# Moving the tile loads of the attention stage from ScalarE's DMA queue to SyncE's

## The chip, the cores and the metric

The kernel runs on one core of a Trainium2 chip. Its time is the device time of that core in microseconds (us), from the first to the last instruction of the program with what lies around them. The core has five engines with a stream of instructions each: TensorE (PE in the profile; its weight loads are PEld), VectorE (DVE), ScalarE (ACT), GpSimd (POOL) and SyncE (SP). SP computes nothing: it waits on semaphores and issues DMA transfers. ACT can issue transfers too; then the issue stands in ACT's stream, between its own arithmetic. A row of the profile writes such an issue as SPq or ACTq.

## The reference

A graph network of four layers over 2708 nodes with 512 features. Each layer is `x = layernorm(x + layer(x, adj))`. Only layer 0 is touched here, an attention of 8 heads with key size 64 under an adjacency mask:

```
adj     = max(adjacency, eye)
keys, queries, values = x @ Wks[h], x @ Wqs[h], x @ Wvs[h]
atts    = queries @ keys.T / 8 - 1e16 * (1 - adj)
atts    = softmax(atts, axis=-1)
out     = sum over heads of  atts @ values @ Wo[h]
```

Layer 1 is relu(adj @ x @ W.T + b), layer 2 an edge attention over x @ edge_w, and layer 3 the relu of a degree-normalized adjacency product. All is float32 on the outside; inside, each operand is split into a high and a low float16 half.

## The kernel before

**Tiles.** The 2708 rows (padded to 2816) make T = 22 tiles of 128 query rows. The layers run one after the other, each as a projection and then a stage over the tiles. The change lies in `attention`, the stage of layer 0, which takes the span from about 219 to 1390 us.

**One unit.** For each tile and each of 8 heads (176 units) the kernel does: scores q·k in three pieces of PSUM (PE, `scores`); mask and running maximum (DVE, `mask`, `largest`); exp (ACT, `exp`); then the probabilities must be transposed, keys to the partitions, before PE multiplies them by the values. The columns 0 to 1535 (`FAR`, two pieces of 1024 and 512) are split into float16 halves (`part`, by POOL and ACT) and transposed by DMA: four `dma_start_transpose` for each unit, issued by SP (line 570), high and low half of each piece. Columns 1536 to 2707 (`near`) are transposed by PE and split by ACT and DVE. `products` on PE multiplies far and near parts by the values (line 661).

**Software pipeline.** Every engine runs the same loop of steps, a step being one head h of a tile t. In step (t, h) PE computes scores of unit i, ACT's exp, POOL's split and SP's transposes belong to unit i-1, PE's transposes (`turn`) to unit i-2, and PE's `far_products` and `near_products` to unit i-3. Buffers of the probabilities are two deep. Each engine's stream is in program order and engines meet in semaphores alone: SP waits for `part_high` and `part_low` (the split is done) and `far_used` (PE has read the buffer, line 568); PE waits for `far_ready` (the transposes have landed, line 670). At h = 5 and 6 PE also turns and projects the finished tile, at h = 6 SP stores it (`norm.store`, line 439). Tiles 3 to 20 are a loop of two tiles in its body; the others are written out.

**The loads.** The next tile's inputs are fetched by `loads` (line 720), called at the end of each step of ACT: at h = 0 to 3 the adjacency in four parts (`ADJ_PARTS`, three of 768 columns and one of 404, line 555), at h = 4 and 5 the two halves of q (line 550), at h = 7 the residual rows (line 735). POOL turns each adjacency part into a bias at h = 2, 3, 5, 5 (`BIAS_STEPS`, line 593). For tile 0 SP loads them ahead of its loop.

Of the kernel before, what the change touches and what calls it, by code (L numbers as in the profile page):

```python
# [23 lines left out]
P = 128  # L24
# [3 lines left out]
KD = 64  # L28
T = -(-N // P)
# [22 lines left out]
def wait_apart(eng, sem, value, met):  # L52


    if not isinstance(value, int):
        value = eng.to_reg(value)
    eng.wait_ge(met, 1)  # L57
    eng.wait_ge(sem, value)  # L58
# [91 lines left out]
def after(m, u):  # L150

    return (m, 1) if u == 0 else (m + 1, 0)
# [221 lines left out]
def before(m, u):  # L374

    return (m, 0) if u == 1 else (m - 1, 1)


def is_tile(m, u, t):

    return isinstance(m, int) and 2 * m + u == t
# [72 lines left out]
ADJ_PARTS = [(c, min(6 * P, N - c)) for c in range(0, N, 6 * P)]  # L454
# [5 lines left out]
def attention(nc, layer, x_rows, out_rows, q_rows, adj_rows, kk, vv, wo, ident):  # L460
# [5 lines left out]
    with ExitStack() as ctx:  # L466
        s = Scope(nc, ctx, "att", layer)
        adj = s.sb("adj", [P, 2, NP])
        off_diag = s.sb("off_diag", [P, P])
        xres = s.sb("xres", [P, D])  # L470
        q = s.sb("q", [P, 2, 2, 2, J, P], F16)
# [10 lines left out]
        norm = Norm(s, outs=1)  # L482
# [4 lines left out]
        adj_loaded = [[s.sem(f"adj_loaded{n}{u}") for u in range(2)] for n in range(len(ADJ_PARTS))]  # L487
        q_loaded = [s.sem(f"q_loaded{u}") for u in range(2)]
        xres_loaded = s.sem("xres_loaded")
# [5 lines left out]
        slot_free = s.sem("slot_free")  # L495
# [16 lines left out]
        misc_free = s.sem("misc_free")  # L512
# [3 lines left out]
        PER_TILE = NC * H  # L516

        def all_steps(eng, step):


            def tile(m, u):
                for h in range(H):
                    if is_tile(m, u, 0):
                        step(m, u, h, lambda back: h >= back)
                    elif is_tile(m, u, T):
                        step(m, u, h, lambda back: h < back)
                    else:
                        step(m, u, h, lambda _back: True)

            for t in range(3):  # L530
                tile(t // 2, t % 2)
            pairs(eng, 3, T - 1, tile)
            tile(T // 2 - 1, 1)
            tile(T // 2, 0)

        def unit(m, u, h, back):


            m, u = (m, u) if h >= back else before(m, u)
            h = (h - back) % H  # L540
            t = 2 * m + u
            return t * H + h, t, u, h, t * (H // 2) + h // 2

        def early(i, count):

            return isinstance(i, int) and i < count

        def load_q(queue, t, u, half):

            queue.dma_start(q[half * KD:half * KD + KD, u, :, :, :, :].rearrange("p e a j r -> p e (a j r)"),  # L550
                            q_rows[bass.ds(t * P, P), :].rearrange("(e p) n -> p e n", e=2)).then_inc(q_loaded[u], 16)

        def load_adj(queue, u, t, n):
            lo, width = ADJ_PARTS[n]
            queue.dma_start(adj[:, u, lo:lo + width], adj_rows[bass.ds(t * P, P), lo:lo + width]) \
                .then_inc(adj_loaded[n][u], 16)

        @block.sync
        def _(sp):
            def step(m, u, h, on):  # L560
                if on(1):
                    i, _t, _u, h1, same = unit(m, u, h, 1)
                    v = h1 % 2
                    for a, made in enumerate((part_high, part_low)):
                        for c, (lo, width) in enumerate(FAR):
                            k = slice(lo // P, (lo + width) // P)
                            if not early(i, 2):
                                wait_apart(sp, far_used[c], i - 1, pad_clear)
                            wait_apart(sp, made[c], i + 1, pad_clear)
                            sp.dma_start_transpose(far[a][:, v, k, :], part[a][:, v, lo:lo + width]) \  # L570
                                .then_inc(far_ready[c][v], 16)
                if h == 6 and not is_tile(m, u, 0):
                    norm.store(sp, out_rows, *before(m, u))

            for half in range(2):
                load_q(sp, 0, 0, half)
            for n in range(len(ADJ_PARTS)):
                load_adj(sp, 0, 0, n)
            all_steps(sp, step)
            norm.all_stored(sp)  # L580

# [135 lines left out]

        @block.scalar
        def _(act):
            def loads(m, u, h):  # L720


                t = 2 * m + u
                if not is_tile(m, u, T) and not is_tile(m, u, T - 1):
                    _m1, u1 = after(m, u)
                    if h < len(ADJ_PARTS):
                        if h == 0 and not is_tile(m, u, 0):
                            act.wait_ge(slot_free, PER_TILE * t)
                        load_adj(act, u1, t + 1, h)
                    elif h < len(ADJ_PARTS) + 2:  # L730
                        load_q(act, t + 1, u1, h - len(ADJ_PARTS))
                if h == 7 and not is_tile(m, u, T):
                    if not is_tile(m, u, 0):
                        act.wait_ge(misc_free, 2 * t)
                    act.dma_start(xres[:, :], x_rows[bass.ds(t * P, P), :]).then_inc(xres_loaded, 16)

            def exp(i, v, c):
                lo, width = PIECES[c]
                if c == 0:
                    act.wait_ge(nmax_ready, i + 1)  # L740
                nc.scalar.activation(sc[:, v, lo:lo + width], sc[:, v, lo:lo + width], ACT.Exp,  # L741
                                     bias=nmax[:, v:v + 1]).then_inc(exp_done, 1)

            def near_halves(i, v, g):
                tiles = TURN_GROUPS[g]
                w, n = P * len(tiles), tiles[0] - TK
                if g == 0 and not early(i, 2):
                    act.wait_ge(near_used, i - 1)
                act.wait_ge(turned, NT * i + g + 1)
                nc.scalar.activation(near[0][:, v, n:n + len(tiles), :],  # L750
                                     ps_t[:, g, 0:w].rearrange("p (k r) -> p k r", r=P), ACT.Copy) \
                    .then_inc(near_high[g], 1)

            def step(m, u, h, on):
                if h == 5 and not is_tile(m, u, 0):
                    act.wait_ge(misc_full, 2 * (2 * m + u) - 1)
                    nc.scalar.activation(ot[:, 0, :, :], ps_misc[:, :].rearrange("p (j r) -> p j r", j=J),
                                         ACT.Copy, scale=O_S / V_S).then_inc(misc_high, 1)
                if on(4):
                    i, _t, ou, h4, _same = unit(m, u, h, 4)  # L760
                    act.wait_ge(near_used, i + 1)
                    nc.scalar.activation(pv[:, ou, h4, :], ps_pv[:, 0:KD + 1], ACT.Copy).then_inc(pv_out, 1)
                if on(1):
                    i, _t, _u, h1, same = unit(m, u, h, 1)
                    v = h1 % 2
                    exp(i, v, 0)
                if on(2):
                    i2, _t, _u, h2, _same = unit(m, u, h, 2)
                    near_halves(i2, h2 % 2, 0)
                if on(1):  # L770
                    exp(i, v, 1)
                if on(2):
                    near_halves(i2, h2 % 2, 2)
                    near_halves(i2, h2 % 2, 1)
                if on(1):
                    lo, width = FAR[1]
                    if not early(i, 2):
                        act.wait_ge(far_ready[1][v], 32 * same)
                    act.wait_ge(exp_done, NC * i + 2)
                    nc.scalar.activation(part[0][:, v, lo:lo + width], sc[:, v, lo:lo + width], ACT.Copy) \  # L780
                        .then_inc(part_high[1], 1)
                    exp(i, v, 2)
                loads(m, u, h)

            all_steps(act, step)

        @block.vector
# [599 lines left out]
def build(nc, x, adj, adj_cols, wk, wq, wv, wo, w1, b1, w2, b2, node_w, edge_w, w3, b3, out):  # L1387
# [4 lines left out]
    with ExitStack() as outer:  # L1392
# [23 lines left out]
        with ExitStack() as ctx:  # L1416
# [4 lines left out]
            with ExitStack() as inner:  # L1421
# [15 lines left out]
                def queries(_t, u, bank):  # L1437
# [6 lines left out]
                        prefetch=[(row[:, :], vector.broadcast_to([P, D])) for row, vector in  # L1444
                                  ((b1_row, b1), (b2_row, b2), (b3_row, b3), (node_row, node_w))])
            attention(nc, s, x, x1, q_rows, adj, kk, vv, output, ident)

        with ExitStack() as ctx:
# [66 lines left out]
```

## Time and profile before

| | us |
|---|---|
| runs of the kernel | 2717.30, 2723.04, 2726.08 (median 2723.04) |
| the profiled execution's own time | 2717.3 |
| its span | 2715.5 |
| of it, attention (the window read below) | 1164 |

The profile is of one execution. Its page gives for each engine its busy time and share of the span; register, semaphore and DMA-issuing instructions are not counted as busy, so SP, which does only these, has no busy row. An engine can then be full without the page saying so. What SP does is read from the timeline of its issues, from the durations of those issues by line, and from its waits. Of a wait the profile says who waited, at which line, for which engine, how long in total, how many times, and the longest. A transfer has two durations: that of its issue (how long the issuing stream is occupied) and that from issue to landing.

### The profile page before, as it was taken

How to read it: one execution, taken by the hardware profiler on the slowest of the kernel's cores; microseconds unless marked ns; L12 is line 12 of the kernel's file. 1: busy time of each engine (PE TensorE's matmuls, PEld its weight loads, DVE VectorE, ACT ScalarE, POOL GpSimd, SP SyncE). 2: the span in 40 equal slices, each digit the busy share in tenths (PEclk: the TensorE clock that was granted, in tenths of full speed). 3: DMA queues.
4: the chain of work that ended last, by engine and by line, in shares of the span. 5: the costliest groups of instructions: out<-in, count | busy, mean ns of one | idle time of the engine just before them, and what ended most of it. 6: DMA issues, size and time to landing. Idle time of an engine off the chain costs nothing. (4 is left out here: it accounts for less than half of the span.)

```text
span 2715.5 us, 68616 instructions
## 1 busy us (share of the span) xinstructions
PE 2525.4 (93%) x25068; PEld 1572.4 (58%) x25068; DVE 1661.3 (61%) x3036; ACT 1356.6 (50%) x2024; POOL 1125.5 (41%) x946
## 2 busy tenths in 40 slices
PE   7997998999899989999969999798999999979998
PEld 6884766767667667667744444574444444434443
DVE  3446988889889889898943222455445555633222
ACT  3335777777778678777833222223342333323221
POOL 0006877778778778777830222000111111110222
PEclk9998999999999999999979999899999999989999
DMA  3118999999999999999863555313546767642554
GB/s 128 62 55 151 179 170 163 167 162 172 155 166 175 155 162 182 158 170 166 154 146 91 178 203 178 119 46 95 155 144 175 181 169 203 182 129 88 200 204 147
DMA packets 789166, 412.94 MB, mean 152 GB/s; under 512 B 701921, under 2 KB 723169, under 8 KB 780513
## 3 DMA queue, kind: packets, MB, share of 16 engines
q1 hardware_dynamic: 767648, 363.96, 59.7%
q10 hardware_dynamic: 21312, 45.90, 7.2%
q8 instruction: 171, 2.80, 0.4%
q14 instruction: 35, 0.28, 0.0%
HBM read 201.15 MB, written 38.44 MB: 88 GB/s over the span
## 5 line engine op out<-in xcount | busy, mean ns | idle before, releaser
L741 ACT ACTIVATE att_scores<-att_scores,att_nmax 128x1024 f32<-128x1024 f32 x528 | 551.6, 1045 | 150.1 <-DVE att_nmax L807 147.7
L600 POOL TENSOR_TENSOR att_part_low<-att_scores,att_part_high 128x1024 f16<-128x1024 f32 x352 | 574.2, 1651 | 62.7 <-ACT att_part_high L780 52.4
L797 DVE CUSTOM_DVE_ANT_0 att_scores<-att_slots,att_adj 128x1024 f32<-128x1024 f32 x528 | 573.1, 1086 | 39.4 <-PE att_slots L641 35.6
L641 PE MATMUL att_slots<-l_kk,att_q 128*128 128x512 f16 x2112 | 483.8, 363 | 62.7 <-issue 41.4
L1343 PE MATMUL a_ps<-l_y,a_adj 128*128 128x512 f16 (+1 forms) x1936 | 430.1, 381 | 9.0 <-DVE a_adj L1357 4.7
L823 DVE TENSOR_TENSOR att_near_low<-att_ps_t,att_near_high 128x512 f16<-128x512 f32 x528 | 314.5, 596 | 37.0 <-ACT att_near_high L750 36.2
L641 PEld LDWEIGHTS att_slots<-l_kk,att_q 128*128 128x128 f16 x2112 | 190.3, 99 | 247.0 <-issue 62.6
L750 ACT ACTIVATE att_near_high<-att_ps_t 128x512 f16<-128x512 f32 x528 | 255.5, 519 | 155.7 <-PE att_ps_t L652 154.1
L1343 PEld LDWEIGHTS a_ps<-l_y,a_adj 128*128 128x128 f16 (+1 forms) x1936 | 182.7, 98 | 256.5 <-issue 40.7
L1088 PE MATMUL edge_ps_o<-l_sup,edge_pt_high 128*128 128x512 f16 x968 | 288.0, 379 | 0.0
L652 PE MATMUL att_ps_t<-all_ident,att_scores 128*128 128x128 f32 x1760 | 259.4, 279 | 12.5 <-DVE att_near_low L823 9.4
L1327 ACT ACTIVATE a_adj<-l_adj 128x2816 f16<-128x2816 f32 x44 | 112.0, 2549 | 298.3 <-DMA l_adj<-in_adj_cols 277.9
L611 POOL CAST att_part_high<-att_scores 128x1024 f16<-128x1024 f32 x176 | 182.4, 1036 | 172.4 <-ACT att_scores L741 166.0
L661 PE MATMUL att_ps_pv<-l_vv,att_far_high 128*128 128x65 f16 (+1 forms) x4224 | 220.3, 193 | 12.4 <-DMA att_far_low<-att_part_low 12.2
L661 PEld LDWEIGHTS att_ps_pv<-l_vv,att_far_high 128*128 128x128 f16 x4224 | 212.7, 98 | 18.2 <-DMA att_far_low<-att_part_low 13.9
L1074 PE MATMUL edge_slots<-l_ht 128*128 128x512 f16 x1104 | 203.3, 345 | 16.1 <-DVE edge_mx L1182 14.5
L652 PEld LDWEIGHTS att_ps_t<-all_ident,att_scores 128*128 128x128 f32 x1760 | 188.6, 138 | 44.2 <-DVE att_near_low L823 11.8
L661 PE MATMUL att_ps_pv<-l_vv,att_far_low 128*128 128x65 f16 x2112 | 213.8, 195 | 0.0
L661 PEld LDWEIGHTS att_ps_pv<-l_vv,att_near_high 128*128 128x128 f16 x3520 | 181.9, 97 | 42.5
L661 PE MATMUL att_ps_pv<-l_vv,att_near_high 128*128 128x65 f16 x3520 | 201.5, 192 | 0.0
L1029 POOL TENSOR_TENSOR edge_xb<-edge_xres,all_b_row 128x512 f32<-128x512 f32 x22 | 28.6, 1302 | 414.1 <-DVE edge_residual L1226 406.3
L661 PE MATMUL att_ps_pv<-l_vv,att_near_low 128*128 128x65 f16 x1760 | 195.2, 193 | 0.0
(150 smaller groups left out, 3986.5 us busy)
## 6 DMA issues: line engine op xcount, KB each, us to landing
l_adj<-in_adj_cols SPq DMA_DIRECT2D x44, 1408.0 KB, 6.2
l_adj_tiles<-in_adj SPq DMA_DIRECT2D x22, 1354.0 KB, 6.1
att_adj<-in_adj ACTq DMA_DIRECT2D x63, 384.0 KB, 3.7
p_x_in<-x SPq DMA_DIRECT2D x66, 256.0 KB, 2.6
a_xres<-x SPq DMA_DIRECT2D x44, 256.0 KB, 2.8
att_q<-q_rows ACTq DMA_DIRECT2D x42, 256.0 KB, 4.0
scores_rows<-edge_raw SPq DMA_DIRECT2D x8, 842.0 KB, 3.5
p_x_in<-in_x SPq DMA_DIRECT2D x22, 256.0 KB, 2.7
```

The costliest lines, as they stand in the source:

```text
L600: nc.gpsimd.tensor_tensor(out=part[1][:, v, lo:lo + width], in0=sc[:, v, lo:lo + width], in1=part[0][:, v, lo:lo + width], op=ALU.subtract ...
L611: nc.gpsimd.tensor_copy(part[0][:, v, lo:lo + width], sc[:, v, lo:lo + width]) \
L641: mm = nc.tensor.matmul(slots[:, slot, z:z + w], q[:, u, h % 2, a, h // 2, :], kk[:, h, lo + z:lo + z + w], start=a == 0, stop=a == 1)
L652: mm = nc.tensor.transpose(ps_t[0:r, g, n * P:(n + 1) * P], sc[:, v, k * P:k * P + r], ident[:, :])
L661: mm = nc.tensor.matmul(ps_pv[:, 0:cols.stop - cols.start], halves[a][0:r, v, n, :], vv[0:r, k, h, cols], start=k == 0 and a + b == 0, sto ...
L741: nc.scalar.activation(sc[:, v, lo:lo + width], sc[:, v, lo:lo + width], ACT.Exp, bias=nmax[:, v:v + 1]).then_inc(exp_done, 1)
L750: nc.scalar.activation(near[0][:, v, n:n + len(tiles), :], ps_t[:, g, 0:w].rearrange("p (k r) -> p k r", r=P), ACT.Copy) \
L797: nc.vector.tensor_tensor_reduce(out=sc[:, v, lo:lo + width], in0=slots[:, (NC * h + c) % 2, 0:width], in1=adj[:, u, lo:lo + width], scale ...
L823: nc.vector.tensor_tensor(out=near[1][:, v, n:n + len(tiles), :], in0=ps_t[:, g, 0:w].rearrange("p (k r) -> p k r", r=P), in1=near[0][:, v ...
L1074: mm = nc.tensor.matmul(slots[:, slot, z:z + w], ht[a][:, j, bass.ds(t * P, P)], ht[b][:, j, lo + z:lo + z + w], start=k == 0, stop=k == l ...
L1088: mm = nc.tensor.matmul(ps_o[:, u, :], pt[a][0:r, k, :], sup[b][0:r, k, :], start=k == 0 and a + b == 0, stop=k == T - 1 and a == 1)
L1343: mm = nc.tensor.matmul(ps[:, u, :], a16[0:r, u, k, :], y[b][0:r, k, :], start=k == 0 and b == 0, stop=k == T - 1 and b == 1)
```

## The change

The functions `load_q` and `load_adj` and the function `loads` move into SP's block, so that the 148 loads of the attention stage (84 adjacency parts, 42 halves of q, 22 residual tiles) are issued by SP behind the four transposes of the same step. The waits of `loads` move with them, now SP's. Sizes, semaphores and the step in which each load stands stay. In SP's step the store at h = 6 is now part of `loads`. ACT's stream loses the issues and the two waits.

```
-        def load_q(queue, t, u, half):
-            queue.dma_start(q[...], q_rows[...]).then_inc(q_loaded[u], 16)
-        def load_adj(queue, u, t, n):
-            ...
         @block.sync
         def _(sp):
+            def load_q(t, u, half):
+                sp.dma_start(q[...], q_rows[...]).then_inc(q_loaded[u], 16)
+            def load_adj(u, t, n):
+                ...
+            def loads(m, u, h):
+                t = 2 * m + u
+                if not is_tile(m, u, T) and not is_tile(m, u, T - 1):
+                    _m1, u1 = after(m, u)
+                    if h < len(ADJ_PARTS):
+                        if h == 0 and not is_tile(m, u, 0):
+                            sp.wait_ge(slot_free, PER_TILE * t)
+                        load_adj(u1, t + 1, h)
+                    elif h < len(ADJ_PARTS) + 2:
+                        load_q(t + 1, u1, h - len(ADJ_PARTS))
+                if h == 6 and not is_tile(m, u, 0):
+                    norm.store(sp, out_rows, *before(m, u))
+                if h == 7 and not is_tile(m, u, T):
+                    if not is_tile(m, u, 0):
+                        sp.wait_ge(misc_free, 2 * t)
+                    sp.dma_start(xres[:, :], x_rows[bass.ds(t * P, P), :]).then_inc(xres_loaded, 16)
+
             def step(m, u, h, on):
                 ...                       # the four transposes, as before
-                if h == 6 and not is_tile(m, u, 0):
-                    norm.store(sp, out_rows, *before(m, u))
+                loads(m, u, h)
...
         @block.scalar
         def _(act):
-            def loads(m, u, h):
-                ...                       # the same body, issued by act
             def step(m, u, h, on):
                 ...
-                loads(m, u, h)
```

SP's stream in the loop, two steps, before (a row is line, operation, written tile, read tile and shape; ISA and REGISTER_ALU rows compute addresses and values of waits):

```order
L570 DMA_TRANSPOSE att_far_high<-att_part_high 128x8x128
L570 DMA_TRANSPOSE att_far_high<-att_part_high 128x4x128
L570 DMA_TRANSPOSE att_far_low<-att_part_low 128x8x128
L570 DMA_TRANSPOSE att_far_low<-att_part_low 128x4x128
L56 ISA
L56 REGISTER_ALU
L570 DMA_TRANSPOSE att_far_high<-att_part_high 128x8x128
L570 DMA_TRANSPOSE att_far_high<-att_part_high 128x4x128
L570 DMA_TRANSPOSE att_far_low<-att_part_low 128x8x128
L570 DMA_TRANSPOSE att_far_low<-att_part_low 128x4x128
```

and with the change, the steps h = 1 and 2:

```order
L557 DMA att_adj<-in_adj 128x768
L56 REGISTER_ALU
L589 DMA_TRANSPOSE att_far_high<-att_part_high 128x8x128
L589 DMA_TRANSPOSE att_far_high<-att_part_high 128x4x128
L589 DMA_TRANSPOSE att_far_low<-att_part_low 128x8x128
L589 DMA_TRANSPOSE att_far_low<-att_part_low 128x4x128
L557 ISA
L557 DMA att_adj<-in_adj 128x768
L56 REGISTER_ALU
L589 DMA_TRANSPOSE att_far_high<-att_part_high 128x8x128
L589 DMA_TRANSPOSE att_far_high<-att_part_high 128x4x128
```

Between the last transpose of one step and the first of the next there is now a load and its address arithmetic.

ACT's stream at the end of such a step in the loop, before:

```order
L750 ACTIVATE att_near_high<-att_ps_t 128x512
L780 ACTIVATE att_part_high<-att_scores 128x512
L741 ACTIVATE att_scores<-att_scores,att_nmax 128x916
L555 DMA att_adj<-in_adj 128x768
L762 ACTIVATE att_pv<-att_ps_pv 128x65
L741 ACTIVATE att_scores<-att_scores,att_nmax 128x1024
```

and with the change:

```order
L751 ACTIVATE att_near_high<-att_ps_t 128x512
L779 ISA
L780 ISA
L781 ACTIVATE att_part_high<-att_scores 128x512
L742 ACTIVATE att_scores<-att_scores,att_nmax 128x916
L763 ACTIVATE att_pv<-att_ps_pv 128x65
```

The load between two activations is gone from ACT; nothing else there has moved.

## Rows read from the trace of the kernel before

**Rows 1.** The page: busy us, share of the span, instructions of each engine.

```profile
PE 2525.4 (93%) x25068; PEld 1572.4 (58%) x25068; DVE 1661.3 (61%) x3036; ACT 1356.6 (50%) x2024; POOL 1125.5 (41%) x946
```

**Rows 2.** Attention: its length, busy of PE, PEld, DVE, ACT, POOL, clock, DMA.

```profile
226.00:1390.00 1164.00, 1088.60 (x15801) 802.55 (x15800) 1030.34 (x2051) 872.29 (x1427) 894.30 (x696) 0.98 0.95 165
```

**Rows 3.** Line 570, attention: an issue's ns min/median/max, first and last start.

```profile
L570 SPq DMA_TRANSPOSE att_far_high<-att_part_high x352: 1188/1232/2457, 226.0 to 1380.6; - x176
L570 SPq DMA_TRANSPOSE att_far_low<-att_part_low x352: 1188/1231/2474, 228.9 to 1384.0; - x176
DMA to landing us min/median/max: 2.4/3.8/6.7
```

**Rows 4.** Timeline of SP: start, length, engine, line, transfer (x2 is two issues).

```profile
708.04 3.59 SPq L570 DMA_TRANSPOSE att_far_high<-att_part_high  x2
711.79 2.58 SPq L570 DMA_TRANSPOSE att_far_low<-att_part_low  x2
714.60 2.59 SPq L570 DMA_TRANSPOSE att_far_high<-att_part_high  x2
717.35 3.00 SPq L570 DMA_TRANSPOSE att_far_low<-att_part_low  x2
...
736.72 2.58 SPq L570 DMA_TRANSPOSE att_far_low<-att_part_low  x2
739.51 0.41 SPq L439 DMA_DIRECT2D x<-att_x_out  x1
740.25 2.67 SPq L570 DMA_TRANSPOSE att_far_high<-att_part_high  x2
```

**Rows 5.** Waits of SP in attention: us in total, times, longest.

```profile
SPq L58 <- PE att_ps_pv L661: 32.6, 11, 4.9
SPq L58 <- ACT att_part_high L780: 17.1, 23, 1.4
SPq L58 <- POOL att_part_low L600: 9.6, 15, 0.8
```

**Rows 6.** Waits of PE in attention, as rows 5.

```profile
PE att_slots L641 <- issue: 41.4, 15, 5.1
PE att_ps_pv L661 <- DMA att_far_low<-att_part_low: 12.2, 16, 1.8
```

**Rows 7.** PE's timeline, far products of one unit: the wait before, in brackets.

```profile
711.91 0.23 PE L661 MATMUL att_ps_pv<-l_vv,att_far_high 128*128 128x65 f16 x2 [0.25 <-DMA att_far_low<-att_part_low]
```

**Rows 8.** Issues of the loads by line, columns as rows 3.

```profile
L555 ACTq DMA_DIRECT2D att_adj<-in_adj x84: 334/340/408, 207.8 to 1296.5; - x84
L550 ACTq DMA_DIRECT2D att_q<-q_rows x42: 603/626/714, 244.0 to 1308.2; - x42
L550 SPq DMA_DIRECT2D att_q<-q_rows x2: 595/670/744, 207.9 to 208.6; - x2
L735 ACTq DMA_DIRECT2D att_xres<-in_x x22: 330/350/381, 262.1 to 1372.5; - x22
```

**Rows 9.** ACT's timeline around one load, columns as rows 4.

```profile
701.51 0.87 ACT L750 ACTIVATE att_near_high<-att_ps_t 128x256 f16<-128x256 f32 x2 [0.36 <-PE att_ps_t L652]
701.85 0.36 ACTq L555 DMA_DIRECT2D att_adj<-in_adj  x1
```

**Rows 10.** Waits of ACT in attention, as rows 5.

```profile
ACT att_near_high L750 <- PE att_ps_t L652: 154.1, 141, 6.6
ACT att_scores L741 <- DVE att_nmax L807: 128.7, 142, 2.3
```

**Rows 11.** DMA queues, 702 to 704.5 us: packets, MB, share of 16 engines.

```profile
q10 hardware_dynamic: 129, 0.37, 55.0%
q1 hardware_dynamic: 127, 0.02, 45.6%
```

**Rows 12.** The same, 705 to 707.5 us.

```profile
q1 hardware_dynamic: 1968, 0.49, 99.0%
```

**Rows 13.** The same, 717 to 719 us: the queue of instruction fetches.

```profile
q8 instruction: 1, 0.02, 3.5%
```

More of the change, by code:

```diff
@@ L546, in early @@
             return isinstance(i, int) and i < count
-        def load_q(queue, t, u, half):
-            queue.dma_start(q[half * KD:half * KD + KD, u, :, :, :, :].rearrange("p e a j r -> p e (a j r)"),
-                            q_rows[bass.ds(t * P, P), :].rearrange("(e p) n -> p e n", e=2)).then_inc(q_loaded[u], 16)
-        def load_adj(queue, u, t, n):
-            lo, width = ADJ_PARTS[n]
-            queue.dma_start(adj[:, u, lo:lo + width], adj_rows[bass.ds(t * P, P), lo:lo + width]) \
-                .then_inc(adj_loaded[n][u], 16)
         @block.sync
         def _(sp):
+            def load_q(t, u, half):
+                sp.dma_start(q[half * KD:half * KD + KD, u, :, :, :, :].rearrange("p e a j r -> p e (a j r)"),
+                             q_rows[bass.ds(t * P, P), :].rearrange("(e p) n -> p e n", e=2)).then_inc(q_loaded[u], 16)
+            def load_adj(u, t, n):
+                lo, width = ADJ_PARTS[n]
+                sp.dma_start(adj[:, u, lo:lo + width], adj_rows[bass.ds(t * P, P), lo:lo + width]) \
+                    .then_inc(adj_loaded[n][u], 16)
+            def loads(m, u, h):
[14 more added lines that the diff above has]
+                    sp.dma_start(xres[:, :], x_rows[bass.ds(t * P, P), :]).then_inc(xres_loaded, 16)
             def step(m, u, h, on):
@@ L571, in step @@
                                 .then_inc(far_ready[c][v], 16)
-                if h == 6 and not is_tile(m, u, 0):
-                    norm.store(sp, out_rows, *before(m, u))
+                loads(m, u, h)
             for half in range(2):
-                load_q(sp, 0, 0, half)
+                load_q(0, 0, half)
             for n in range(len(ADJ_PARTS)):
-                load_adj(sp, 0, 0, n)
+                load_adj(0, 0, n)
             all_steps(sp, step)
@@ L719, in _ @@
         def _(act):
-            def loads(m, u, h):
[L723 to L735, printed above, removed]
             def exp(i, v, c):
```

## The prediction

> **What bounds the kernel now.** The page comes first. PE is busy for 2525.4 us, 93% of the span, DVE 61%, ACT 50%, and SP has no row at all [rows 1]. Read alone this says: PE is the bound, and ACT has room, so taking DMA issues from ACT should bring little. But the change touches SP in one stage, so the stage is read next. Attention runs from 226 to 1390 us: PE is busy 1088.6 of 1164 us (94%), DVE 1030.3 (89%), ACT 872.3 (75%), and DMA traffic has a share of 0.95 [rows 2]. Two engines are nearly full, and the one in question is not in the row.
>
> SP is read from its issues. A transpose occupies SP for 1.23 us at the median, never below 1.19 [rows 3], and there are 704 of them, four for each of 176 units: at the median 704 x 1.23 = 866 us. The timeline shows how they stand: a low pair of 711.79 + 2.58 ends at 714.37, the next high pair starts at 714.60, ends at 717.19, and the low pair follows at 717.35 [rows 4]. The gaps are 0.23 and 0.16 us, which is what SP's own semaphore and register instructions take. So in these steps SP waits for nobody: its work is already there when it comes. Its waits over all of attention confirm it: 32.6 + 17.1 + 9.6 = 59.3 us [rows 5]. From the first transpose at 226.0 to the end of the last at 1384.0 + 1.2 are 1159 us [rows 3], so SP is occupied for about 1100 of 1159 us, 95%. It is the fullest stream of the stage, ahead of PE, and the page's busy line cannot show it.
>
> Does anyone feel it when SP is late? PE does: it waits for transposes to land 16 times, 12.2 us in total [rows 6], for instance 0.25 us at 711.9, in the far products of one unit [rows 7]. The waits are short because PE, SP and DVE are balanced and two buffers couple them, not because there is much slack. PE's own hole is 41.4 us of waits put down to issue, the longest 5.1 us [rows 6]; SP's largest item, up to 4.9 us at a time for PE [rows 5], is its echo: while PE stands, SP runs out of free buffers.
>
> **What is removed from ACT.** 84 issues of 0.340, 42 of 0.626 and 22 of 0.350 us [rows 8]: 28.6 + 26.3 + 7.7 = 62.6 us of ACT's stream. I value this at zero. In the timeline the load's issue at 701.85 (0.36 us) lies wholly within two activations that run from 701.51 to 702.38 [rows 9]: ACT's arithmetic goes on behind the issue. And ACT waits 154.1 us for PE and 128.7 us for DVE in this stage [rows 10], so time given to it would turn into longer waits. The bounds are 0 and a gain of 62.6 us, the latter if every issue had held up PE; rows 9 and 10 are near the former.
>
> **What is added to SP.** The nearest row is the store that SP already issues between two steps. The low pair ends at 736.72 + 2.58 = 739.30 and the next transpose starts at 740.25: a gap of 0.95 us instead of 0.23, so the inserted transfer costs SP 0.72 us, of which its issue is 0.41 and the rest its wait and address arithmetic [rows 4]. An adjacency load has a wait at h = 0 alone, and that one is met by then, as SP comes there after the last unit of the tile before, so I take 0.65 for it and for the residual load. A half of q takes 0.626 instead of 0.340 us to issue [rows 8], so 0.65 + 0.29 = 0.94. Sum: 84 x 0.65 + 42 x 0.94 + 22 x 0.65 = 54.6 + 39.5 + 14.3 = 108 us on SP. The lower bound are the bare issues, 62.6 us; the upper one takes 0.72 for each, and for q 0.72 - 0.41 + 0.744 = 1.05 with SP's own longest q issue [rows 8]: 60.5 + 44.1 + 15.8 = 120 us.
>
> **What of it reaches the end.** SP has 59.3 us of waits into which the addition can sink. Not all of them can be used: where PE stands for 5 us, SP, with two buffers ahead, still runs dry for a part. I keep 10 us of waits and let 49 be filled. 108 - 49 = +59 us. Queued behind each inserted load are the four transposes of the next unit; for them wait PE (line 670), POOL's and ACT's split two units later (lines 609 and 778), and through PE everybody. Within a tile the delay should show where loads stand in a row, steps 1 to 5, while step 7's load falls behind the store's step where SP waits anyway.
>
> The other places of the move cost nothing by themselves. Transposes land 2.4 to 6.7 us after their issue, 3.8 at the median [rows 3], and I take the loads to be alike; part n of the adjacency is needed by POOL two steps (some 13 us, 1164/176 = 6.6 each) after its step, q and the residual rows later still. SP issues them up to a step later than ACT did, so POOL's margin shrinks to 2 us or so; if it is gone, the bias step waits, and the transposes with it. The projection of layer 0 and the layers behind are untouched.
>
> The time of the profiled execution is 2717.3 us; with 59 it becomes 2776. The median of the runs lies 5.7 us above that execution; halfway, I predict 2779.
>
> Weighed against the Trainium skill: "DMA: Bandwidth & Descriptors", section "Issuing engines are not separate DMA queues", says that transfers started by SP, ACT or GpSimd run on the same 16 engines anyway, and that the choice only saves the sequencer's time to start one, which is usually small beside the transfer. The first half fits rows 11 and 12. By the second half this change would cost nothing and the time would stay at 2723. Here the trace disagrees with "small": a transpose's issue is 1.23 us against 3.8 to landing, and four of them with their gaps take 5.6 of the 6.6 us that a unit has.
>
> **Rivals.**
> *No change: SP's lateness is hidden.* For it: PE at 94% [rows 2], only 12.2 us of waits for transposes [rows 6]. Against it: SP's total after the change would be 1100 + 108 = 1208 us in a stage of 1164, which no buffer hides; it needs the addition to be no more than SP's waits. At the lower bound it nearly is: 62.6 - 59.3 = +3, time 2720 to 2726. Chance 0.13.
>
> *Faster: ACT's queue is what stretches the transposes.* Some transpose issues take up to 2.47 us [rows 3]. The four pairs from 708.04 to 720.35 take 3.59, 2.58, 2.59 and 3.00 us [rows 4], over the plain 2.58 that is 1.44 us in two units, or at that rate 127 us in 176. If traffic or issues of the second queue cause it, and one queue ends it, SP gains 127 and pays 108, and PE gets back its 12.2 us of waits for transposes: 2717 - 12 = 2705. It decides if over 108/127 = 85% of the stretching goes with the second queue. Against it: at 717 to 719, where the 3.00 stands, one packet of the instruction queue is under way [rows 13] and none of ACT's queue. So the stretching follows instruction fetches, which stay. Chance 0.07.
>
> *Much slower: one queue in strict order.* While a load of 0.37 MB moves, 129 packets on ACT's queue, only 127 packets of transposes move in 2.5 us [rows 11], against 1968 in a like stretch without one [rows 12]. The transposes thus stand nearly still for a load already now, which is why I add nothing for the shared queue. If the order makes them wait for the whole load on top, 55% of 2.5 = 1.4 us, at the three tight steps of 21 tiles, that is 88 us more: 2864. A missed bias margin would act alike. Chance 0.10.
>
> The Trainium skill, same page, section "Queues, rings and completion order", says that a DMA engine takes packets from its queues in turn. By that rule two queues would share evenly and the merge to one would cost the transposes up to those 88 us; rows 11 show 127 packets where an even share would be hundreds, so there is little sharing to lose.
>
> **How the numbers follow.** The forecast (SP's added issues less its waits) has 0.70 and by its bounds reaches from 2720 (all sinks) to 2837 (120 us, none sinks); its own likely range is 2745 to 2825. Within 0.3% (8 us around 2723, about what a measurement can tell from no change) lies the first rival, 0.13; faster 0.07; slower 0.70 + 0.10 = 0.80. The range 2724 to 2832 leaves out the faster case, part of the first rival and most of the much slower one.
>
> **What would show it.** In the trace after: SP's gap between steps 0.85 to 1.2 us where a load stands, 0.23 at none; SP's waits in attention down from 59 to 10 or 20 us; PE's waits for far transposes up by several tens of us; attention longer by about 59 us and the rest as before; ACT's waits longer by as much. Wrong would be: SP's waits stay near 59 with the time as before (hidden), transposes' median or stretching lower (faster case), landing times far above 3.8 us or POOL waiting for the adjacency at line 594 (strict order), or a load's gap well off 0.65.

## The result and the profile after

| | before | after |
|---|---|---|
| median of the runs (us) | 2721.41 (2717.30 to 2726.08, 4 runs) | 2766.03 (2759.41 to 2773.42, 4 runs) |
| the profiled execution's own time | 2717.3 | 2765.6 |
| its span | 2715.5 | 2763.7 |

The ratio is 1.0168, with a 95% interval of 1.0145 to 1.0192: the change costs 45 us. The profiled executions differ by 48.3.

The page and a table by stages say where it went (stretch, its length, busy us of PE, PEld, DVE, ACT and POOL, clock, DMA share, GB/s):

```profile
PE 2536.4 (92%) x25068; PEld 1575.8 (57%) x25068; DVE 1690.2 (61%) x3036; ACT 1360.0 (49%) x2024; POOL 1127.7 (41%) x946
...
226.00:1435.00 1209.00, 1097.13 (x15762) 803.53 (x15761) 1059.31 (x2052) 875.84 (x1426) 895.37 (x696) 0.98 0.93 159
1438.00:2763.00 1325.00, 1240.95 (x6780) 611.57 (x6780) 541.10 (x853) 408.95 (x476) 226.09 (x234) 0.97 0.50 152
```

The last transpose of the stage ended at 1385 us before and ends at 1433 now; the 1325 us behind attention are as long as before. ACT's busy time in the stage is 875.8 where it was 872.3 [rows 2]: nothing of its arithmetic went away. The loss is in attention. Of the busy times only DVE's rose much, by 29 us (1030.3 to 1059.3). 23 of these are one line, the 3-column operation at 807, whose mean went from 755 to 884 ns. That mean doesn't go with the time: it is 706 ns in a kernel below that is 64 us slower than the kernel before (the tiny transfers) and 749 in one that is 30 us faster. What sets it stays open.

SP's timeline in the changed kernel, three steps of one tile, columns as in rows 4:

```profile
733.98 0.42 SPq L557 DMA_DIRECT2D att_adj<-in_adj  x1
734.64 2.60 SPq L589 DMA_TRANSPOSE att_far_high<-att_part_high  x2
737.40 2.97 SPq L589 DMA_TRANSPOSE att_far_low<-att_part_low  x2
740.57 0.42 SPq L557 DMA_DIRECT2D att_adj<-in_adj  x1
741.23 2.62 SPq L589 DMA_TRANSPOSE att_far_high<-att_part_high  x2
744.01 3.22 SPq L589 DMA_TRANSPOSE att_far_low<-att_part_low  x2
747.43 0.70 SPq L552 DMA_DIRECT2D att_q<-q_rows  x1
748.36 2.64 SPq L589 DMA_TRANSPOSE att_far_high<-att_part_high  x2
```

From 737.40 + 2.97 = 740.37 to 741.23 are 0.86 us where 0.23 stood before [rows 4], so an adjacency load costs SP 0.63 to 0.64; around the q load it is 748.36 - 747.23 = 1.13. The waits of SP in the stage (total, times, longest), which answer to rows 5, and then those of PE, which answer to rows 6:

```profile
SPq L58 <- POOL att_part_high L629: 13.4, 1, 13.4
SPq L58 <- ACT att_part_high L781: 3.4, 4, 1.0
SPq L58 <- PE att_ps_pv L679: 1.3, 3, 1.0
SPq L58 <- POOL att_part_low L618: 0.4, 1, 0.4
...
PE att_ps_pv L679 <- DMA att_far_low<-att_part_low: 64.4, 69, 2.6
PE att_slots L659 <- issue: 31.5, 14, 4.0
```

The 13.4 us are one wait at the start of the stage, which the kernel before has too (14.0 us, ahead of its window). Without it SP waits 5 us in 1200: the stream is full. And PE waits 64.4 us for transposes, where it waited 12.2. The reader may note two rows that the sum of the prediction did not have. PE's waits put down to issue fell from 41.4 to 31.5. And POOL now waits for the adjacency:

```profile
POOL att_adj L612 <- DMA att_adj<-in_adj: 51.0, 40, 3.2
```

Added up over all issues of the stage, SP's ledger is (my sums over the rows of the timeline): the 147 loads between two transposes take, with their gaps, 84.7 + 49.0 + 25.5 = 159 us, the stores 7 us more than before, the plain gaps and waits between transposes 95 less (187 to 92), the transposes' own issues 23 less (953 to 930). Together +48, the whole difference. Some of the stretching that the 704 transposes lost now falls on the loads' issues: an adjacency issue has a median of 0.425 us and a longest of 1.82, where on ACT no one took over 0.41 [rows 8].

```profile
L557 SPq DMA_DIRECT2D att_adj<-in_adj x88: 332/425/1822, 209.8 to 1350.2; - x88
L589 SPq DMA_TRANSPOSE att_far_high<-att_part_high x352: 1188/1237/2505, 226.3 to 1428.6; - x176
```

### The profile page after: what moved, and what is told of

It is laid out like the page before. It is cut to its first block and busy times, and to the rows that moved or that the text cites. A ratio compares the mean times of both kernels' runs of the same rounds, so it can differ in the third digit from the quotient of the medians.

```text
span 2763.7 us, 68614 instructions
## 1 busy us (share of the span) xinstructions
PE 2536.4 (92%) x25068; PEld 1575.8 (57%) x25068; DVE 1690.2 (61%) x3036; ACT 1360.0 (49%) x2024; POOL 1127.7 (41%) x946
## 5 line engine op out<-in xcount | busy, mean ns | idle before, releaser
L659 PE MATMUL att_slots<-l_kk,att_q 128*128 128x512 f16 x2112 | 484.6, 365 | 51.4 <-issue 31.5
L679 PE MATMUL att_ps_pv<-l_vv,att_far_high 128*128 128x65 f16 (+1 forms) x4224 | 219.0, 193 | 64.6 <-DMA att_far_low<-att_part_low 64.4
L679 PEld LDWEIGHTS att_ps_pv<-l_vv,att_far_high 128*128 128x128 f16 x4224 | 207.1, 98 | 83.5 <-DMA att_far_low<-att_part_low 45.8
```

What stands on the lines that cost most here:

```text
L659: mm = nc.tensor.matmul(slots[:, slot, z:z + w], q[:, u, h % 2, a, h // 2, :], kk[:, h, lo + z:lo + z + w], start=a == 0, stop=a == 1)
L679: mm = nc.tensor.matmul(ps_pv[:, 0:cols.stop - cols.start], halves[a][0:r, v, n, :], vv[0:r, k, h, cols], start=k == 0 and a + b == 0, sto ...
```

## The experiments

**Theory A** is the prediction's: SP's stream is full, and its occupation is what the change costs. **Theory B**: the bytes of the loads now stand in order with the transposes in one queue, and the transposes land later. A third candidate is the adjacency's lateness on POOL. Each kernel ran beside the kernel before on the same chip; a distance is to that one's median.

**The issues without the bytes.** Loads stay on ACT; SP issues a tiny transfer in each of their places.

```
+            def extra(m, u, h):
+                ...
+                wait_apart(sp, tiny_loaded, 16 * k, pad_clear)
+                sp.dma_start(tiny[:, :], x_rows[0:P, 0:2]).then_inc(tiny_loaded, 16)
```

> The loads stay on ACT as before; SP issues in their places 147 transfers of 8 bytes a row (1 KB each) that nobody reads but SP's own next one. It costs SP the issue, and the DMA queues next to nothing. Theory A (SP's stream is full; what counts is its occupation): some 147 x 0.65 = 96 us on SP less about 50 of waits, so 2721 + 40 to 50 = 2760 to 2771, close to the changed kernel's 2766; SP's waits in attention go from 59 to under 20 us, PE's waits for far transposes from 12 up to 50 to 70. Theory B (the loads' bytes in strict order in one queue delay the transposes): no bytes have moved, so 2721 to 2728. Theory C (ACT's relief or its loss matters): also 2721.

Measured: 2786.28 against 2722.31, +64; ratio 1.0232 (1.0217 to 1.0247). The issues, then SP's waits (first wait of the stage left out by the window) and PE's:

```profile
L569 SPq DMA_DIRECT2D att_tiny<-in_x x147: 336/429/1671, 213.0 to 1398.9; - x147
...
SPq L58 <- PE att_ps_pv L673: 15.1, 9, 3.3
SPq L58 <- ACT att_part_high L792: 11.1, 8, 1.9
...
PE att_ps_pv L673 <- DMA att_far_low<-att_part_low: 62.9, 74, 2.8
PE att_slots L653 <- issue: 40.4, 14, 5.2
```

1 KB each costs as much as 0.38 MB each, and more than the changed kernel. The transposes land after 3.7 us at the median, where it was 3.8 [rows 3], so they are issued later and do not take longer. More than the whole loss thus comes about with next to no bytes in SP's queue and with the adjacency loaded by ACT: neither theory B nor POOL's lateness is needed for it. That it is 64 and not 40 to 50 was not expected. By SP: 147 gaps of 0.85 instead of 0.22 are 93 us, and its waits fell by 59.3 - 26.2 = 33, which leaves 60. The changed kernel fills more of the waits, has 9 us less at PE's issue holes (taken up below), and its PE is busy 7 us less (1097.1 against 1104.5, at a granted clock of 0.98 against 0.97). These are what the traces show beside the 19 us between the two kernels; no run takes them apart.

**Half the loads on SP, twice.** Once q and the residual rows on SP and the adjacency on ACT, once the reverse.

```
 # q and residual on SP. In SP's loads:
                     if h < len(ADJ_PARTS):
-                        ... load_adj(u1, t + 1, h)
+                        pass
 # and at the end of ACT's step:
+                act_loads(m, u, h)             # the adjacency alone
```

> Only the 42 halves of q and the 22 residual loads are issued by SP, the 84 adjacency loads by ACT. Theory A with SP's waits as a reserve of 59 us for the whole stage: 42 x 0.88 + 22 x 0.66 = 51 us are added, less than the reserve, so 2721 to 2731. A variant of A in which the reserve can only be used where it lies (steps 5 to 7 of a tile, where these loads stand) says the same. Rival (each load on SP costs its share, no reserve): 45 us x 51/110 = 21, so 2742. Strict order by bytes: 16.4 of 45.9 MB, +16 us, 2737.

> The complement of the run with q and the residual rows on SP: only the 84 adjacency loads are issued by SP. Theory A with one reserve for the whole stage (SP's 59 us of waits, half used up without much loss, as +11 for 51 added us showed): 84 x 0.64 = 54 us added, so +10 to +15, 2732 to 2738. Theory A with a reserve that lies at steps 5 to 7 of a tile while these loads stand at steps 0 to 3, where SP had none: +25 to +35, 2747 to 2757. Strict order by bytes (29.5 of 45.9 MB): +29, 2751.

Measured: q and residual on SP 2733.76 against 2722.31, +11 (ratio 1.0036, 1.0022 to 1.0050); adjacency on SP 2762.32 against 2726.80, +36 (1.0142, 1.0115 to 1.0170). By issues they add nearly the same to SP, 51 and 54 us. SP's waits of the first (all of three lines) and of the second:

```profile
SPq L58 <- PE att_ps_pv L677: 8.2, 8, 1.5
SPq L58 <- ACT att_part_high L790: 7.2, 12, 1.0
SPq L58 <- POOL att_part_low L616: 2.9, 4, 0.8
...
SPq L58 <- PE att_ps_pv L673: 34.7, 14, 5.3
SPq L58 <- ACT att_part_high L789: 10.1, 13, 1.4
SPq L58 <- POOL att_part_low L612: 4.4, 7, 0.8
```

The first filled 41 of 59 us of waits, the second 10. 51 - 41 = 10, and 11 were measured. 54 - 10 = 44, less 12 us of stretching that left the transposes (953 to 941, my sums), and 36 were measured. So the reserve is no pool that a load can use wherever it stands. Added up by step in the trace of the kernel before (my sums), SP's waits are 20.6 us at h = 6, 0.4 at h = 7, 38.8 at h = 0 and none at h = 1 to 5. A load stands behind the transposes of its step: the residual load at h = 7 and the second half of q at h = 5 come just ahead of a wait, the adjacency at h = 0 to 3 ahead of none. For the second run the variant of theory A that has it so said +25 to +35, and +36 came. For the first both variants said 2721 to 2731, and 2733.76 lies above. Two things weaken the comparison. Strict order by bytes had +16 and +29 and misses by only 5 and 7; it is the tiny transfers that speak against it. And PE's issue waits are 32.3 us in the first and 40.9 in the second, so up to 9 of the 25 us between the two may come from the hole taken up below and not from where the loads stand. The two halves add up to 47, the changed kernel's 45.

**The adjacency later on POOL.** `BIAS_STEPS = (2, 3, 5, 5)` becomes `(3, 4, 5, 5)`.

> As the changed kernel, but POOL makes the biases of the first two adjacency parts one step later (BIAS_STEPS 3, 4, 5, 5 instead of 2, 3, 5, 5), so that its 51 us of waits for the adjacency should fall to under 15. Theory A (SP is full, POOL's waits are only where the lateness shows): no change, 2760 to 2770. Rival (the lateness of the adjacency on POOL is the price): 2766 - 20 to 45 = 2721 to 2746.

Measured: 2766.20, ratio 1.0164 (1.0150 to 1.0179), as the changed kernel. POOL's wait is gone, and the time isn't:

```profile
POOL att_adj L612 <- DMA att_adj<-in_adj: 6.2, 11, 1.5
POOL att_part_high L629 <- DMA att_far_low<-att_part_low: 79.3, 51, 3.7
```

The second line was 59.0 us in the changed kernel: POOL waits for transposes instead. A new wait of 51 us was a place where lateness showed, not a cause.

**One adjacency load a tile, on SP and on ACT.** The four loads at h = 0 to 3 become one of 1354 KB at h = 0, POOL's waits go to it; first in the changed kernel, then in the kernel before.

```
+                        if h == 0:
+                            ...
+                            sp.dma_start(adj[:, u1, 0:N], adj_rows[bass.ds((t + 1) * P, P), :]) \
+                                .then_inc(adj_loaded[0][u1], 16)
```

> As the changed kernel, but the adjacency of the next tile comes in one load of 1354 KB at h = 0 instead of four at h = 0 to 3: 63 issues fewer on SP, the same bytes in the same queue. Theory A: 63 x 0.64 = 40 us less on SP, so the time falls from 2766 by 30 to 40 us to 2726 to 2736. Theory B (bytes in order): the load blocks the queue for some 5 us in one piece instead of 1.4 four times, no gain, 2766 or above, and landing times of the transposes at h = 1 of 8 us or more.

> As the kernel before (loads on ACT), but the adjacency of the next tile in one load of 1354 KB at h = 0. It separates the size of the burst from the queue it is in. If the burst hurts because the transposes stand behind it in one queue: 2722 to 2730, transposes at h = 1 landing in under 5 us. If the DMA engines are blocked by it from whatever queue: 2750 to 2795, landing above 6 us.

Measured: on SP 2794.88 against 2722.31, +73 (1.0267, 1.0251 to 1.0283); on ACT 2776.12 against 2726.80, +49 (1.0172, 1.0148 to 1.0196). Theory A failed here: 63 issues fewer made it 28 us slower than the changed kernel. The SP timeline around one such load, and the landing of the transposes in that stretch (min/median/max); the last line is the landing with the load on ACT:

```profile
501.49 0.34 SPq L570 DMA_DIRECT2D att_adj<-in_adj  x1
502.15 4.93 SPq L591 DMA_TRANSPOSE att_far_high<-att_part_high  x2
507.25 4.65 SPq L591 DMA_TRANSPOSE att_far_low<-att_part_low  x2
...
DMA to landing us min/median/max: 6.1/7.7/8.4
...
DMA to landing us min/median/max: 6.1/6.3/7.4
```

Pairs that take 2.6 us to issue take 4.9 and 4.7 behind the large load. The three transposes of each stretch land after 6 to 8 us instead of 3.8 [rows 3], and with the load on SP, PE waited up to 4.6 us at a time for one. It happens with the load on ACT's queue too, so it is not the order in one queue: a burst holds up transposes from either queue, as rows 11 had shown on a small scale. In both kernels the issues of the 704 transposes add up to 995 and 996 us where they were 953 (my sums), so in SP's stream the burst shows as some 42 us of stretching. The run with the load on ACT is the clean one: POOL waits for no adjacency in it. With the load on SP, POOL has a wait of its own, which may be part of the +73:

```profile
POOL att_adj L613 <- DMA att_adj<-in_adj: 68.1, 20, 5.9
```

In both, PE is also slower: its busy time in attention is 1113.5 us with the load on SP and 1105.0 with it on ACT, where it was 1088.6 [rows 2], at a granted clock of 0.96 and 0.97 instead of 0.98. How much of the 73 and 49 us that makes was not separated. The size of a load is thus a price of its own, beside the number of issues, and one that theory A does not contain.

**Relieving SP.** The two pieces of each half are transposed by one instruction, so SP issues 2 instead of 4 for each unit, of the same bytes.

```
-                        for c, (lo, width) in enumerate(FAR):
-                            ...
+                        if not early(i, 2):
+                            wait_apart(sp, far_used[1], i - 1, pad_clear)
+                        for c in range(len(FAR)):
                             wait_apart(sp, made[c], i + 1, pad_clear)
-                            sp.dma_start_transpose(far[a][:, v, k, :], part[a][:, v, lo:lo + width]) \
-                                .then_inc(far_ready[c][v], 16)
+                        sp.dma_start_transpose(far[a][:, v, :, :], part[a][:, v, :]) \
+                            .then_inc(far_ready[0][v], 16)
```

PE and ACT wait for `far_ready[0]` in place of either.

> As the changed kernel (all loads on SP), but the two pieces of each half are transposed by one instruction of 1536 columns instead of 1024 and 512: 352 transposes instead of 704, the same bytes. If an issue costs about 1.2 us whatever its size, SP sheds 352 x 1.35 = 475 us and is half idle; theory A then says that the loads on SP cost nothing: 2705 to 2725. If the issue grows with the size (2.4 us for 1536 columns), nothing is shed: 2760 to 2770. Strict order by bytes: the bytes are as they were, 2755 to 2770.

> As the kernel before (loads on ACT) with the merged transposes. Theory A: SP no longer binds, PE's 12 us of waits for transposes go, 2700 to 2720, and the distance to the changed kernel with merged transposes is under 10 us. If later waits for both pieces cost more than the issues saved: above 2722. The loads' place costs what it did if the distance to the run before this one stays 45.

Measured: with all loads on SP 2696.86 against 2726.80 (0.9881, 0.9858 to 0.9904), and once more in a later series:

> The merged transposes with all loads on SP once more, on the chip of the two others: 2694 to 2700 if the difference from all on ACT (2709) is real.

2695.44 against 2721.70 (0.9902, 0.9884 to 0.9921). With all loads on ACT 2709.38 against 2726.80 (0.9937, 0.9922 to 0.9953). The issues with all loads on SP (min/median/max ns), an issue with all loads on ACT, then SP's waits and PE's with all on SP:

```profile
L588 SPq DMA_TRANSPOSE att_far_high<-att_part_high x176: 1278/1478/2885, 226.7 to 1359.1; - x176
L588 SPq DMA_TRANSPOSE att_far_low<-att_part_low x176: 1281/1443/3076, 229.8 to 1361.1; - x176
...
L569 SPq DMA_TRANSPOSE att_far_high<-att_part_high x176: 1274/1816/2322, 225.1 to 1372.2; - x176
...
SPq L58 <- ACT att_part_high L780: 168.2, 145, 4.2
SPq L58 <- POOL att_part_low L617: 84.5, 148, 1.1
SPq L58 <- PE att_ps_pv L678: 48.5, 26, 4.7
...
PE att_slots L658 <- issue: 35.0, 16, 3.4
PE att_ps_pv L678 <- DMA att_far_low<-att_part_low: 3.5, 4, 2.3
```

A transpose of 1536 columns takes at least 1.27 us to issue, one of 1024 at least 1.23 and one of 512 at least 1.19: the least cost is nearly all in the instruction. The medians of the 1536 are 1.44 to 1.82 us, well above the least, but with half the instructions the transposes' issues still fall from 930 to 574 us (my sums, all loads on SP). SP has 300 us of waits, PE hardly waits for a transpose (3.5 us in 4 waits), and the same move of 148 loads that cost 45 us now gains 12. That is theory A's strongest support, and this is the fastest version of the study, 26 to 30 us ahead of the kernel before. In size theory A missed twice here: it had 2705 to 2725 for all loads on SP, and 2696.86 came; it had a distance of under 10 us between the two, and 12.5 came.

**Where the 12 us come from.** PE's issue holes (its waits put down to issue) were 31 to 35 us in one group of kernels and 40 to 42 in the other. I first put it down to the place of the q loads.

> Merged transposes, q and residual rows issued by SP, adjacency by ACT. With merged transposes the kernel with all loads on SP was 12 us faster than the one with all on ACT. In the seven traces with 1024/512 and merged transposes so far, PE's waits put down to issue are 31 to 35 us where SP issues q, 40 to 42 where ACT does. Theory Q (the place of the q loads makes this gain): 2697 to 2702 against 2697 with all on SP, PE's issue waits 30 to 36. Theory R (ACT's relief in proportion to the issues taken, 34 of 63 us): about 2703, between the two.

> Merged transposes, adjacency issued by SP, q and residual rows by ACT. Theory Q: 2706 to 2711, as with all on ACT, PE's issue waits 39 to 43. Theory R: about 2704. In neither does the adjacency on SP cost anything, as SP has over 200 us of waits.

Measured: q and residual on SP 2698.19, adjacency on SP 2709.86, all on SP 2695.44, against 2721.70 (ratios 0.9908, 0.9954, 0.9902). The gain goes with q or the residual rows, not with the adjacency. A group of rows then named another suspect: the jump at the end of the loop's body (line 143), in ns, for PE and for ACT. Before, after, with merged transposes and only the adjacency on SP, and PE's with merged transposes and all loads on ACT:

```profile
L143 PEldq COMPARE_BRANCH  x9: 83/5085/5509, 469.7 to 1323.9; - x9
L143 ACTq COMPARE_BRANCH  x9: 44/50/54, 469.7 to 1324.0; - x9
...
L143 ACTq COMPARE_BRANCH  x9: 40/45/45, 479.9 to 1368.2; - x9
L143 PEldq COMPARE_BRANCH  x9: 83/3907/4429, 480.3 to 1368.7; - x9
...
L143 PEldq COMPARE_BRANCH  x9: 83/4361/4900, 458.8 to 1313.3; - x9
L143 ACTq COMPARE_BRANCH  x9: 44/50/54, 458.9 to 1313.3; - x9
...
L143 PEldq COMPARE_BRANCH  x9: 83/4305/5080, 459.3 to 1314.1; - x9
```

PE's jump takes 5.1 us where ACT's starts with it (469.7 both), and 3.9 where ACT's starts 0.4 us ahead (479.9 and 480.3). The last thing in ACT's body ahead of the jump is the residual load at h = 7. So the last run moved it alone.

> Merged transposes; only the 22 residual loads are issued by SP, adjacency and q by ACT. In all nine traces so far PE's jump at the end of the loop's body takes 3.6 to 3.9 us at the median where the residual load (h = 7, the last thing in ACT's body) is not on ACT, and ACT's own jump then comes 0.4 us ahead of PE's; where it is on ACT the two jumps start within 0.1 us of each other and PE's takes 4.3 to 5.2 us. Theory X (it is the residual load next to the jump, not q): 2697 to 2701, PE's jump at 3.5 to 3.8 us, ACT's 0.4 us ahead. Theory Q (the q loads): 2706 to 2711, PE's jump 4.3 us.

Measured: 2700.19 against 2725.69 (0.9901, 0.9882 to 0.9919). The jumps, and PE's issue waits in this kernel and with all loads on ACT:

```profile
L143 ACTq COMPARE_BRANCH  x9: 44/50/54, 460.2 to 1306.4; - x9
L143 PEldq COMPARE_BRANCH  x9: 83/3465/3764, 460.7 to 1306.9; - x9
...
PE att_slots L645 <- issue: 31.1, 15, 3.4
...
PE att_slots L640 <- issue: 41.0, 16, 4.7
```

22 issues taken from ACT, at one place, bring most of the gain: the ratio is 0.9901, with all loads on SP 0.9881 and 0.9902, with all on ACT 0.9937. PE's issue waits are 10 us shorter, and the jumps make up 7 of them: eight turns at 4.3 - 3.5 = 0.84 us each (the ninth jump, 83 ns, leaves the loop). Where the other 3 come from isn't known. That it is the residual load next to the jump is shown; why two jumps that start together make PE's longer is not. A fetch of instructions by both at once would fit, but no run tested it.

## Why the prediction was right, and where it was off

- **Time and range.** 2779 was forecast, 2766 measured, the range held it.
- **What bounds the stage.** SP's full stream. Shown: the tiny transfers cost 64 us with 1 KB each, and with half the transpose instructions the loads on SP cost nothing.
- **What is added to SP.** 0.65 for a load, 0.94 for a half of q; the median gaps grew by 0.64 (adjacency), 0.66 (residual) and 0.88 (q). 108 us forecast, 83 x 0.64 + 42 x 0.88 + 22 x 0.66 = 105 measured at the medians, 127 with the stretching that falls on the loads (159 less 147 gaps of 0.22).
- **What sinks into waits.** 49 of 59 us forecast; SP's waits fell from 59.3 to 5.1, so 54. With 105 and 54 the sum would be +51, and the two profiled executions differ by 48.
- **What is removed from ACT.** Valued at zero; this step failed. The issues of the adjacency are indeed worth nothing on ACT, but with the residual load in front of the loop's jump PE's jump took 1.2 us more a turn (5085 ns at the median, 3907 without it), some 10 us in all, and PE's issue waits fell from 41.4 to 31.5. PE's issue waits of 41.4 us stood in the rows, and I named them as a fixed hole and did not ask what sets its length. The bound of 62.6 held it. That the residual load shortens the time was tested with merged transposes alone; that its 10 us reach the end in the changed kernel, where SP is full, no run shows.
- **The 13 us between 2779 and 2766.** On SP's account 3 us are the loads (105, not 108), 5 the waits filled (54, not 49), 3 the rest, as the profiled executions differ by 48; the other 2 lie in the runs, whose medians differ by 45. The gain at the jump is no further term there: if it reaches the end, it should lie within the waits that SP lost, as the prediction read 32.6 us of these as the echo of PE's hole; that is argued, not shown.
- **Unpriced side effects.** POOL's margin for the adjacency, put at 2 us, was in fact used up at h = 2 and 3 (51 us of waits), and that had no price: with the margin restored the time stayed. The prediction had named POOL's waiting as a sign of strict order. The sign came and meant something else: the adjacency is issued later, and lands as soon after its issue as before (3.6 us for the large parts, 3.7 before). Some 23 us of stretching left the transposes, part of it for the loads' own issues.
- **The rivals.** Hidden: refuted by a difference well clear of the interval. Faster through less stretching: the transposes' issues fell by 23 us in all, not by the 85% of 127 it needed, and the two half moves show 12 us of it at most. Strict order: nothing of it in the changed kernel, where the transposes land at a median of 3.3 to 3.7 us (3.7 to 3.8 before); but with a load of 1354 KB the effect exists, from both queues.
- **The pages.** The Trainium skill's sentence in "DMA: Bandwidth & Descriptors", "Issuing engines are not separate DMA queues", that the choice of the engine saves only its time to start a transfer, agrees with the tiny transfers, where the start alone cost 64 us. That this time is usually small does not hold here: the 704 transposes' issues fill 953 of 1159 us of SP's stream.

## What to carry to other kernels

A DMA-issuing engine has no busy row; add up its issues and look at the gaps between them before giving it more to do. If the gaps are all of one small size and its waits are few, it is the bound, and each further issue costs its full time except where the waits lie. Cheapest relief is fewer and larger instructions where the cost is in the issue (transposes here), but not larger bursts of bytes in front of something that PE waits for.

## What the runs showed of the hardware

- A DMA transpose took at least 1.19 us to issue for 512 columns, 1.23 for 1024 and 1.27 for 1536 (medians of the last 1.44 to 1.82), a plain transfer 0.34 and half of q with its two-level pattern 0.63 on ACT; on SP, between the transposes, their medians are 0.43 and 0.67. I had expected the issue to grow with the size.
- A load of 1.35 MB holds up transposes that are issued behind it from another queue as well: in the stretch read, they land after 6.1 to 7.4 us instead of 3.8, and the kernel with this load on ACT is 49 us slower.
- The jump at the end of the loop's body takes 3.5 to 3.9 us on PE where ACT's jump starts 0.4 us ahead of it, and 4.3 to 5.2 us where both start together. Whether that distance is the cause was not tested.
